# Two PSUM banks for the recurrent gates, and a four-bit staircase summed by TensorE

**Profiler page.** One profiled execution on the slowest core, in us unless ns is written; L12 is line 12 of the kernel. 1 busy time (PEld: TensorE's weight loads), 2 busy tenths in 40 slices (PEclk: granted clock), 3 DMA queues, 4 the chain that ended last, 5 costly groups with the idle time before them and its releaser, 6 DMA issues. The chain is left out here.

```text
span 2211.8 us, 28990 instructions
## 1 busy us (share of the span) xinstructions
PE 1772.4 (80%) x9724; PEld 1249.5 (56%) x9740; DVE 1261.4 (57%) x2750; ACT 742.0 (34%) x1761; POOL 66.0 (3%) x81
## 2 busy tenths in 40 slices
PE   1788720899857999999599998999979944999992
PEld 1333310355516877778276666667634433999991
DVE  6577779355665766667776665666643231333332
ACT  1254511344321444444254433444422211232220
POOL 0000000000000000000000000000000023000005
PEclk7899955999976999999899999999999956999996
DMA  5000000000143311212400000000042021111103
GB/s 148 29 1 1 1 13 0 11 1 1 54 117 101 102 39 48 51 34 47 130 1 1 1 1 2 1 1 1 1 164 103 0 105 66 33 33 33 34 31 119
DMA packets 65390, 91.82 MB, mean 42 GB/s; under 512 B 4865, under 2 KB 44423, under 8 KB 65014
## 3 DMA queue, kind: packets, MB, share of 16 engines
q1 hardware_dynamic: 61682, 81.83, 12.3%
q0 software_dynamic: 3072, 8.39, 1.2%
q10 hardware_dynamic: 532, 0.25, 0.1%
HBM read 73.44 MB, written 17.02 MB: 41 GB/s over the span
## 5 line engine op out<-in xcount | busy, mean ns | idle before, releaser
L1102 PE MATMUL bank<-tail_parts 128*128 128x512 f32 x2592 | 622.8, 399 | 48.7 <-DVE tail_parts L1509 17.4
L1102 PEld LDWEIGHTS bank<-tail_parts 128*128 128x128 f32 x2592 | 487.4, 191 | 163.7 <-issue 47.6
L1093 ACT ACTIVATE tail_parts<-arena 128x512 fp32r<-128x512 f32 (+1 forms) x241 | 125.4, 554 | 177.5 <-DVE arena L1524 138.8
L2371 ACT ACTIVATE arena<-bank,arena 128x128 f32<-128x128 f32 x312 | 89.3, 369 | 207.8 <-PE bank L2345 106.8
L2345 PE MATMUL bank<-arena,tail_experts 128*128 128x128 f32 x1248 | 145.7, 275 | 0.0
L2345 PEld LDWEIGHTS bank<-arena,tail_experts 128*128 128x128 f32 x1248 | 142.5, 192 | 0.1
L1726 PE MATMUL bank<-arena 128*128 128x512 f32 x256 | 123.2, 607 | 8.6 <-DVE arena L1871 8.6
L1800 ACT ACTIVATE arena<-bank 32x128 f32<-32x128 f32 x256 | 68.8, 269 | 161.2 <-PE bank L1752 156.4
L394 PE MATMUL bank<-arena 128*64 128x384 f32 x512 | 98.4, 505 | 20.2 <-ACT arena L399 20.2
L2395 DVE COPY tail_experts<-arena 128x2048 f32 x39 | 47.8, 1227 | 107.4 <-PE bank L2345 107.4
L1786 ACT ACTIVATE arena<-bank,arena 128x512 f32<-128x512 f32 x128 | 87.9, 689 | 57.4 <-PE bank L1102 52.4
(11 more groups left out here) (317 smaller groups left out, 2561.9 us busy)
## 6 DMA issues: line engine op xcount, KB each, us to landing
arena<-router_weights SPq DMA_DIRECT2D x32, 512.0 KB, 4.9
arena<-in_L_ffn_W_dram SPq DMA_DIRECT2D x16, 512.0 KB, 11.2
arena<-in_L_ffn_W_dram SPq DMA_DIRECT2D x8, 1024.0 KB
arena<-in_L_cond_qkv_w_dram SPq DMA_DIRECT2D x1, 6144.0 KB, 23.1
slot_inputs<-arena SPq DMA_DIRECT2D x2, 2496.0 KB, 18.1
arena<-slot_inputs SPq DMA_DIRECT2D x39, 128.0 KB, 2.0
slot_outputs<-arena SPq DMA_DIRECT2D x39, 128.0 KB, 1.7
arena<-in_x_dram SPq DMA_DIRECT2D x2, 1024.0 KB, 10.8
```

Of the source, the lines that this page charges most:

```text
L1093: return nc.scalar.activation(high, x, ACT.Copy) if by_act else nc.vector.tensor_copy(high, x)
L1102: last = nc.tensor.matmul(to, w(a, k), x(b, k), start=start and k == 0 and i == 0, stop=stop and k == chunks - 1 and i == 2)
L2371: nc.scalar.activation(to[:, a, :], of[:, a * P:(a + 1) * P], ACT.Gelu, bias=m.biasB[:, bass.ds(e * HC + (at + a), 1)]).then_inc(out, 1)
```

**Timings so far.**

| what | value |
|---|---|
| median of 3 runs | 2220.88 us (2220.83 to 2221.25) |
| the profiled execution's own time, and its span | 2213.49 us, 2211.8 us |
| busy share of TensorE, VectorE, ScalarE | 80%, 57%, 34% |
| mean granted clock of TensorE | 0.904 |
| first compare of the staircase to the end of its last scaling | 296.75 to 383.92 us |
| first fill of layer 1 | 387.24 us |

**Reference program.**

```python
def cell(h, x):                              # layers 0 and 1, 32 steps in sequence
    gi = x @ W_ih + b_ih
    gh = h @ W_hh + b_hh
    i_r, i_z, i_n = jnp.split(gi, 3, axis=-1)
    h_r, h_z, h_n = jnp.split(gh, 3, axis=-1)
    r = jax.nn.sigmoid(i_r + h_r)
    z = jax.nn.sigmoid(i_z + h_z)
    n = jnp.tanh(i_n + r * h_n)
    h_new = (1.0 - z) * n + z * h
...
NF4 = jnp.array([-1.0, -0.6962, -0.5251, -0.3949, -0.2844, -0.1848, -0.0911, 0.0, 0.0796, 0.1609, 0.2461, 0.3379, 0.4407, 0.5626, 0.723, 1.0], dtype=jnp.bfloat16)
scaled = (blocks / scalers_1[:, None]).reshape(-1)
idx = jnp.argmin(jnp.abs(scaled[:, None] - NF4), axis=-1)   # 176 K values in each of 3 weights
...
w = NF4[idx] * rep                                          # rep: the scale of the block
...
x = x + ffn0(gru0(cond, x))          # ternary weights, 8-bit activations
x = x + ffn1(gru1(cond, x))          # the three rounded weights
x = x + moe2(cond2(x, cond))
x = x + moe3(attention3(x, cond))
```

**Patch.** The gates get two banks used in turn, and the fill of the next step is put directly behind the matmuls of the step before. It waits for VectorE's read of one step earlier. The staircase becomes 15 compares for each weight, each worth the difference of two neighbouring levels; TensorE multiplies each with the identity and accumulates them in four PSUM banks, and one operation for each bank adds the lowest level and applies the scale. The transposes of the weights stand behind all the sums in TensorE's order, and use other banks.

```diff
-    A, TURN = m.bank[0:2]
+    gates, TURN = (m.bank[0], m.bank[2]), m.bank[1]
...
     def pe_fill(eng, step):
 
-        wait(eng, s.n_summed, done + step)
+        A = gates[step % 2]
+        wait(eng, s.n_summed, done + step - 1 if step > 1 else 0)
...
         if works(g):
             gru.pe_step(pe, g * 2)
+            gru.pe_fill(pe, g * 2 + 1)
...
             pe_gate_up(g, p, 0)
         if works(g):
-            gru.pe_fill(pe, g * 2 + 1)
             gru.pe_turn(pe, g * 2)
...
             gru.pe_step(pe, g * 2 + 1)
+            if works(g + 1):
+                gru.pe_fill(pe, g * 2 + 2)
...
             pe_gate_up(g, p, 1)
         if works(g):
-            if works(g + 1):
-                gru.pe_fill(pe, g * 2 + 2)
             gru.pe_turn(pe, g * 2 + 1)
...
+    level = n.level + [n.pos, n.neg]
...
+    def sums(pe):
+        for c, j in enumerate(js):
+            wait(pe, valued, c - 1)
+            for i in range(steps):
+                pe.wait_ge(lvl, c * steps + i + 1)
+                for q in range(cuts):
+                    last = nc.tensor.matmul(bank[c % 2 * cuts + q][0:NSB, :], m.ident16[0:NSB, 0:NSB],
+                                            flat(level[(c * steps + i) % 4])[:, q * TILE:(q + 1) * TILE], start=i == 0, stop=i == steps - 1)
+                last.then_inc(added, 1)
+
+    def levels(dve, c):
+        v = nc.vector
+        for i in range(steps):
+            at = c * steps + i
+            wait(dve, added, at - 3)
+            v.tensor_scalar(level[at % 4], n.scaled[js[c]], least[i + 1], values[i + 1] - values[i], ALU.is_ge,
+                            ALU.mult).then_inc(lvl, 1)
+
+    def value(dve, c):
...
+        dve.wait_ge(added, (c + 1) * steps)
+        for q in range(cuts):
+            blocks = slice(q * CUT, (q + 1) * CUT)
+            last = v.scalar_tensor_tensor(n.w[j][:, blocks, :], bank[c % 2 * cuts + q][0:NSB, :].rearrange("p (a b) -> p a b", a=CUT),
+                                          values[0], n.scale[j][:, blocks].unsqueeze(2).to_broadcast([NSB, CUT, BLOCK]),
+                                          ALU.add, ALU.mult)
+        last.then_inc(valued, 1)
...
         def _(pe):
 
+            sums(pe)
             pe.wait_ge(n.loaded, 16)
+            pe.wait_ge(valued, 2)
...
         def _(dve):
-            nf4_staircase(nc, m, dve, (2, 0, 1))
+            levels(dve, 0)
+            levels(dve, 1)
+            value(dve, 0)
+            levels(dve, 2)
+            value(dve, 1)
+            value(dve, 2)
...
                 if t < T:
                     gru.pe_step(pe, t)
-                    pe_items(pe, todo[:1])
                     if t + 1 < T:
                         gru.pe_fill(pe, t + 1)
+                    pe_items(pe, todo[:1])
                     gru.pe_turn(pe, t)
```

More of the change, by code:

```diff
@@ L402, in act @@
         eng.wait_ge(s.mm, done + step + 1)
-        nc.scalar.activation(rz, A[:, RZ_AT], ACT.Sigmoid).then_inc(s.rz_sig, 1)
+        nc.scalar.activation(rz, gates[step % 2][:, RZ_AT], ACT.Sigmoid).then_inc(s.rz_sig, 1)
         eng.wait_ge(s.rz_sig, done + step + 1)
@@ L411, in dve @@
         eng.wait_ge(s.rz_sig, done + step + 1)
-        nc.vector.tensor_tensor(t, A[:, HN_AT], r, ALU.mult).then_inc(s.n_gated, 1)
+        nc.vector.tensor_tensor(t, gates[step % 2][:, HN_AT], r, ALU.mult).then_inc(s.n_gated, 1)
         eng.wait_ge(s.n_gated, done + step + 1)
-        nc.vector.tensor_tensor(t, t, A[:, IN_AT], ALU.add).then_inc(s.n_summed, 1)
+        nc.vector.tensor_tensor(t, t, gates[step % 2][:, IN_AT], ALU.add).then_inc(s.n_summed, 1)
         nc.vector.tensor_tensor(zh, z, before, ALU.mult).then_inc(s.z_times, 1)
@@ L759, in nf4_scales, with nf4_staircase @@
     return load, totals, scales
-def nf4_staircase(nc, m, dve, js):
-    n, sem = m.nf4, m.sem
+def nf4_staircase(nc, m, js):
+    n, sem, bank = m.nf4, m.sem, m.bank
     values, least = nf4_steps()
[L768 to L791, removed]
@@ new lines, in nf4_staircase @@
+    steps = len(values) - 1
+    lvl, added, valued = (sem(k) for k in ("nf4_level", "nf4_added", "nf4_valued"))
+    level = n.level + [n.pos, n.neg]
+    flat = lambda v: v.rearrange("p a b -> p (a b)")
+    CUT = TILE // BLOCK
+    cuts = SUPER // CUT
+    def sums(pe):
[7 more added lines that the diff above has]
+                last.then_inc(added, 1)
@@ new lines, in levels @@
+    def levels(dve, c):
[6 more added lines that the diff above has]
+    def value(dve, c):
+        v = nc.vector
+        j = js[c]
+        dve.wait_ge(added, (c + 1) * steps)
[5 more added lines that the diff above has]
+        last.then_inc(valued, 1)
@@ L794, in nf4_w3_by_rows @@
+    return sums, levels, value, valued
 def nf4_w3_by_rows(nc, m, sp):
     n = m.nf4
-    sp.wait_ge(m.sem("nf4_value2"), 1)
+    sp.wait_ge(m.sem("nf4_valued"), 1)
     sp.dma_start(n.dram, n.w[2].rearrange("p a b -> p (a b)")).then_inc(n.stored, 16)
@@ L816, in phase_ffn1_weights @@
     done3, done, out3, out, zero = (sem("f1_" + k) for k in ("w3_transposed", "transposed", "w3_copied", "copied", "zeroed"))
-    value = sem("nf4_value2")
+    sums, levels, value, valued = nf4_staircase(nc, m, (2, 0, 1))
     last_rows = F1 - (F1C - 1) * P
+    TURNED = bank[6:8] + bank[0:2]
     def spread_rows(copy, j, half):
-        src = bank[2 * j + half].bitcast(BF16)
+        src = TURNED[2 * j + half].bitcast(BF16)
         for a in range(8):
@@ L841, in _ @@
                 flat = n.w[j].rearrange("p a b -> p (a b)")
-                pe.wait_ge(value, j + 2)
+                pe.wait_ge(valued, j + 2)
                 for half in range(2):
-                    to = bank[2 * j + half].bitcast(BF16)
+                    to = TURNED[2 * j + half].bitcast(BF16)
                     for a in range(8):
```

**Forecast.** TensorE was taken to set the pace of the new staircase stage. From 2221 us, minus 30 (staircase), minus 12 (layer 1) and plus 3 (layer 0) gave about 2182 us, range 2168 to 2195 us.

**Outcome.** Change in run time: -1.1%.

The changed kernel took 2194.84 us (median of four runs, 2193.97 to 2199.55) beside 2221.07 us for the kernel before: a ratio of 0.9893 with a 95% interval of 0.987 to 0.9915, faster by 26 us (1.1%).

What follows compares the result with a forecast made beforehand.

Steps and rivals of the forecast that it cites:

- The staircase, forecast at minus 30 us: Up to layer 1: about 60 us replace 90 us, as TensorE's sums take over from VectorE's compares and merges.
- the price of TensorE's sums: In the staircase: 180 matmuls of 512 columns at 0.25 us each, 45 us in all.
- for the low clock at the start: In the staircase: 2 us added to TensorE's sums because its clock starts low.
- The price at full clock: In the staircase: eight 384-column matmuls in 1.52 us at full clock, scaled to 0.25 us per 512-column matmul.
- The copies behind the sums: After the staircase's sums: ScalarE's 24 copies of 0.366 us, 9 us, and about 3 us for the third weight, no longer hidden.
- way named for a slower end: TensorE stays at clock 0.50: sums 90 us, stage plus 12, layer 0 loses 13, near 2234 us; chance of slower 0.03.
- Layer 1, forecast at minus 12 us: In layer 1: filling the other bank directly removes the fill's wait for VectorE's sum, minus 12 us.
- The first steps without items: In layer 1: the removed wait saves 0.7 us in the first five steps.
- Steps with three items: In layer 1: the removed wait saves about 0.33 us in 27 steps.
- Layer 0, forecast at plus 3 us: In layer 0: the fill before the gate product delays sigmoid and VectorE by up to 1.9 us, partly slack; plus 3 us.

**Why the prediction was right in direction and wrong in size.**

The forecast was 2182 us, a gain of 39 us; the kernel took 2194.84 us, a gain of 26 us. The side was right, and the shortfall comes from one term. The time lies at the edge of the stated range (2168 to 2195 us) partly by luck: the staircase missed its term by 24 us, while layers 0 and 1 each did 3 us better than forecast, and the medians differ by some us more than the two traces do.

- **The staircase, forecast at minus 30 us, gave 6 us.** The forecast had TensorE, and not VectorE, set the pace of the new staircase, and that was right: VectorE waited 38.7 us for it. The step that failed is the price of TensorE's sums, 45 us at full clock and 2 us more "for the low clock at the start", a figure for which the forecast named no row. TensorE was busy without a gap from 298.6 to 375.4 us, and its granted clock stayed at 0.50 throughout: 180 matmuls took 77.0 us, 0.43 us each, where the forecast had 0.25 us each. The main cause of the shortfall is this low clock, held under products over 88 rows. It is shown by the edit that undoes it: with the same sums over 128 rows and 128 columns instead of 88 and 88, the clock rose to 1.00 within the first sums, they took 40.6 us, and the kernel 2158.05 us, 37 us less. Rows are the partitions that a product sums over, columns the width of the identity. With the columns alone at 128 nothing moved (sums 77.0 us, clock 0.50, kernel 2194.56 us); with the rows alone at 128 it all did (sums 40.8 us, clock 1.00, kernel 2155.64 us; one run each). How many rows would be enough, and why, stays open.
- **What the Trainium skill says of it.** Its page "TensorE: Matmul & The Clock Gate", Part 1, says that the gate sets the clock "based on how busy the PE has been recently". By that rule taken as busy time the change would have gained its full-clock time. This trace differs: a TensorE busy in the whole of every window kept the low clock with 88-row products. The measurement decides. The same part's start-to-start times of a 512-column matmul, 426.7 ns at the low clock and 215.7 ns at the full one, agree with the trace: 0.43 us here, and 0.863 us for four in the 128-row run.
- **The price at full clock was too high as well.** The 0.25 us came from the fill's 384-column matmuls, scaled by columns. A 512-column bf16 matmul cost 0.216 us at full clock. With the clock granted, in the run with 128 rows and columns, the stage gave 42 us (130.69 to 88.67 us), not 30. The copies behind the sums were also overpriced: from the end of the sums to layer 1's first fill passed 7.5 us, where 12 us were forecast. The forecast multiplied ScalarE's 24 copies by their mean of 366 ns to get 9 us, but copies overlap: the same row of the kernel before gives the 24 a busy time of 4.2 us, and in the changed kernel they took 3.9 us.
- **Half of the way named for a slower end came true, at another price.** It had TensorE at 0.50 through the whole staircase, the sums at 90 us and the stage longer by 12 us, and layer 0 slower by 13 us. The clock was as named; at 77.0 us and with the shorter copies the stage still came out 6 us ahead, and layer 0 lost nothing.
- **Layer 1, forecast at minus 12 us, gave 15.** The mechanism was right: the fill no longer waits for VectorE. The first steps without items went from 5.12 to 4.41 us, as forecast. Steps with three items were mis-sized: they went from 6.11 us to 5.90 and 5.44 us in turn, 0.44 us on average where 0.33 were forecast. With the gates changed and the staircase left as before, layer 1 took 167.88 us, against 167.91 with both and 182.97 before.
- **Layer 0, forecast at plus 3 us, gave nothing.** The loss that the forecast saw is in the trace. A full round of two steps grew from 12.85 to 13.07 us, because the fill now stands before the feed-forward block's gate product. In the second step of a round this product's sigmoid starts 2.46 us after the recurrent gates' sigmoid instead of 1.54, and VectorE, which takes its work in order, comes later to the next step. Against this, the first eight steps, which have little beside them, took 39.24 instead of 41.06 us, the first four of them 4.4 instead of 5.1 us each: the same gain as in layer 1's first steps, which the forecast counted in layer 1 alone.

The delayed round in layer 0 can be followed in the timelines. First one line of the kernel before, whose feed-forward sigmoid (L541) followed at 225.44, then the changed kernel:

```profile
223.90 0.39 ACT L403 ACTIVATE arena<-bank 128x256 f32<-128x256 f32 x1 [1.61 <-PE bank L394]
```

```profile
224.23 0.39 ACT L405 ACTIVATE arena<-bank 128x256 f32<-128x256 f32 x1 [1.61 <-PE bank L396]
...
226.69 0.69 ACT L543 ACTIVATE arena<-bank,arena 128x512 f32<-128x512 f32 x1
...
227.42 0.75 DVE L582 SCALAR_TENSOR_TENSOR arena<-bank,arena 128x512 f32<-128x512 f32 x1 [1.08 <-ACT arena L543]
...
230.29 0.39 ACT L405 ACTIVATE arena<-bank 128x256 f32<-128x256 f32 x1 [1.61 <-PE bank L396]
...
231.14 0.68 DVE L596 TENSOR_SCALAR arena<-arena 128x1024 bf16<-128x1024 f32 x1
231.74 0.28 DVE L414 TENSOR_TENSOR arena<-bank,arena 128x128 f32<-128x128 f32 x1
...
233.47 0.33 PE L384 MATMUL bank<-arena 128*128 128x128 f32 x1 [0.22 <-DVE arena L423]
```

The feed-forward block's sigmoid (L543) starts at 226.69, VectorE waits 1.08 us for it (L582, 0.16 us in the kernel before), and its chain ends with L596 at about 231.8. Only then does it take the next step's product (L414), whose gates had been ready since 230.68, 1.06 us before; in the kernel before this delay was 0.64 us. The transpose (L384) now waits for VectorE, where in the kernel before it stood behind the fill.

**What to carry to other kernels.**

When work moves onto a TensorE that has been idle, price it at both clock levels, and do not take a busy engine for a fast one: the granted clock of the new stretch has to be read for the very matmul shape that will run there. Here taking the products over 128 rows instead of 88, with added rows that change no result, cost VectorE's compares nothing measurable (692 and 689 ns) and was worth 37 us, more than the 26 us of the whole change. In a loop where one engine waits for another's last read of a buffer, a second buffer lets the next fill run in the shadow of the arithmetic, but the order of everything behind that fill then has to be checked for what now comes later.

**What the runs showed of the hardware that was not expected.**

- TensorE stayed at 1.2 GHz for 77 us while busy without a gap, with bf16 products of 512 columns over 88 rows of the array; the same products over 128 rows went to 2.4 GHz within the first sums, also where the identity held only zeros in the added rows. Columns of the array, 88 or 128, made no difference at either number of rows. What the chip weighs to come to this is not known from these runs.
- A VectorE compare of bf16 to bf16 took about the same on 88 partitions as on 128: 689 ns for 88 x 2048 and 692 ns for 128 x 2048.
